# Routed expert passes of a four-layer network: one region of rows per expert for both halves of the tokens, 39 blocks, and a wait for the second scatter at the tenth block

**Trace summary.** The page is one execution under the profiler, slowest core; times in us unless marked ns, Lnnn a source line. Parts: engine busy times, 40 slices in busy tenths (PEclk is TensorE's granted clock), DMA queues, the critical chain, the costliest instruction groups (busy, mean ns, idle before and its releaser), DMA issues. The chain is left out here.

```text
span 5444.5 us, 77705 instructions
## 1 busy us (share of the span) xinstructions
PE 4556.1 (84%) x22659; PEld 3211.4 (59%) x22659; DVE 3580.0 (66%) x8891; ACT 2430.6 (45%) x4874; POOL 1859.8 (34%) x2090
## 2 busy tenths in 40 slices
PE   7789998779989798897979878879797988778793
PEld 3367665348755455785656545546565866566672
DVE  6755665777755555676867666657777875566683
ACT  4644554568844444784434333324434541121452
POOL 0000110233423233432744322224365446445444
PEclk9897997889988788998979899989899998888896
DMA  9091000027700001672000000000001860000583
GB/s 405 29 306 51 0 0 1 15 77 268 254 27 16 9 16 39 223 257 107 21 8 1 1 0 0 0 0 1 1 19 44 266 210 20 12 15 17 185 276 108
DMA packets 133156, 449.80 MB, mean 83 GB/s; under 512 B 27392, under 2 KB 33536, under 8 KB 114736
## 3 DMA queue, kind: packets, MB, share of 16 engines
q1 hardware_dynamic: 73584, 330.78, 17.7%
q0 software_dynamic: 32768, 67.17, 4.2%
q10 hardware_dynamic: 26496, 48.25, 2.3%
HBM read 307.66 MB, written 176.18 MB: 89 GB/s over the span
## 5 line engine op out<-in xcount | busy, mean ns | idle before, releaser
L289 POOL DMA_INDIRECT dispatched<-rows,slots x512 | 505.2, 987 | 540.0 <-DVE block_table L474 224.9
L2782 POOL TENSOR_TENSOR p_keep<-p_z,p_hist 128x32 f32<-128x32 f32 x256 | 64.4, 252 | 810.9 <-ACT p_z L2741 810.9
L2486 POOL TENSOR_TENSOR p_keys<-p_k,k_others 128x512 f32<-128x512 f32 x128 | 141.9, 1145 | 423.2 <-ACT p_k L2428 423.2
L296 POOL DMA_INDIRECT rows<-expert_out,slots x256 | 248.5, 971 | 104.4 <-issue 55.8
L60 PE MATMUL bank<-tri 128*128 128x256 bf16 x1991 | 271.5, 278 | 0.0
L102 PE MATMUL bank<-x_sb,k_first 128*128 (+1 forms) x224 | 142.1, 720 | 89.8 <-PEq L2876 38.9
L60 PEld LDWEIGHTS bank<-tri 128*128 128x128 bf16 x1991 | 202.6, 109 | 19.4
L750 DVE TENSOR_TENSOR p2e_low<-p2e_hid,p2e_high 128x512 fp32r<-128x512 f32 x184 | 126.5, 692 | 78.9 <-ACT p2e_high L698 77.6
L2636 PEld LDWEIGHTS bank<-p_hist,k_others 128*128 128x128 f32 x512 | 85.5, 203 | 156.1 <-DVE p_hist L2815 143.3
L750 DVE TENSOR_TENSOR p3e_low<-p3e_hid,p3e_high 128x512 fp32r<-128x512 f32 x184 | 126.5, 692 | 77.6 <-ACT p3e_high L698 76.3
L2738 ACT ACTIVATE p_r<-bank,b_r 128x32 f32<-128x32 f32 x256 | 73.5, 287 | 220.9 <-PE bank L2636 220.9
(11 more groups left out here) (1300 smaller groups left out, 14775.7 us busy)
## 6 DMA issues: line engine op xcount, KB each, us to landing
p2e_wbuf<-weights SPq DMA_DIRECT2D x46, 1026.5 KB, 5.5
p3e_wbuf<-weights SPq DMA_DIRECT2D x46, 1026.5 KB, 5.7
expert_out<-turned_out ACTq DMA_DIRECT2D x184, 256.0 KB
dispatched<-m_w_high SPq DMA_DIRECT2D x36, 1024.0 KB, 27.3
p6e_wbuf<-weights SPq DMA_DIRECT2D x46, 768.0 KB, 5.5
p7e_wbuf<-weights SPq DMA_DIRECT2D x46, 768.0 KB, 5.8
p2e_xin<-dispatched SPq DMA_DIRECT2D x46, 256.0 KB, 5.3
p3e_xin<-dispatched SPq DMA_DIRECT2D x46, 256.0 KB, 5.5
```

The source lines that it names most:

```text
L289: pool.indirect_dma_start(out=self.disp, out_offset=bass.IndirectOffsetOnAxis(ap=self.slots[:, g, at:at + 1], axis=0), in_=self.rows[:, g ...
L296: pool.indirect_dma_start(out=out, out_offset=None, in_=self.ybuf, in_offset=bass.IndirectOffsetOnAxis(ap=self.slots[:, g, at:at + 1], axi ...
L2486: pool.tensor_tensor(keys[n % 4][:, :, :], one, w["head_keys"][:, :, :], ALU.mult)\
```

**Old kernel.**

| what | value |
|---|---|
| time before, median of 3 | 5440.92 us (5434.79 to 5467.21) |
| the profiled execution: its own time, its span | 5446.61 us, 5444.5 us |
| busy share of the span: PE, VectorE (DVE), ScalarE (ACT), GpSimd (POOL) | 84%, 66%, 45%, 34% |
| first product matmul of a pass, start of the last gate matmul: p2e | 1204.7 us, 1512.9 us |
| the same of p3e | 2202.4 us, 2509.2 us |
| the same of p6e | 4224.9 us, 4469.3 us |
| the same of p7e | 5097.2 us, 5342.4 us |
| load of a block's rows, from issue to landing, median | 5.3 to 5.5 us |
| load of a block's weights, from issue to landing, median | 5.5 to 5.8 us |
| one indirect DMA of the scatter, from issue to landing, median | 2.2 us |

**Computes.**

```python
def _L1_ffn_ref(x, gate_w, gate_b, W1, b1, W2, b2):        # used twice, units of 4 x 128
    gate_logits = xf @ gate_w + gate_b
    top_vals, top_idx = jax.lax.top_k(gate_logits, TOP_K)   # 2 of 8
    top_w = jax.nn.softmax(top_vals, axis=-1)
    ...
        h = jax.nn.silu(xf @ W1e + b1e)                     # 128 -> 512
        y = h @ W2e + b2e                                   # 512 -> 128
        return (acc + we[:, None] * y, None)

def _L3_ffn_ref(x, moe_router, moe_w13, moe_w2):            # used twice, units of 2 x 128
    ...
            w13_out = jax.lax.ragged_dot(x_sort, moe_w13, group_sizes)
            gate, up = jnp.split(w13_out, [MOE_DIM], axis=-1)
            hidden = jax.nn.silu(gate) * up                 # 256 wide
            out_dispatch = jax.lax.ragged_dot(hidden, moe_w2, group_sizes)
            out_flat = jnp.zeros_like(x_flat).at[token_ids_sort].add(out_dispatch * w_sort[:, None], mode='drop')

x = x + 0.5 * ffn(layernorm(x))                             # each of the four uses
```

**Patch.** An expert now has one region of 8192 rows. The rows of the second half begin in it right behind the last row of the first half. The blocks come in three kinds ("segments"): blocks full of rows of the first half (solid), blocks in which the boundary between the halves falls or that the first half fills in part (mixed), and blocks of the second half. There are 39 blocks in all: 32 full ones' worth and up to 7 more.

- The table of the first 9 blocks, all solid, is worked out with the first half's choice, in the part of the network before the pass.
- The table of the other 30 needs the counts of both halves. VectorE works it out in small steps inside the block loop of the pass, two steps per unit of work.
- PE, ScalarE and GpSimd wait at the head of the pass for the second half's slots, no longer for its table.
- The load of the rows of block 9 waits for the whole of the second half's scatter. Before, that wait stood at block 23.
- The eight tiles of the first half are combined after blocks 29, 30, ..., 36.

The core of the diff:

```diff
 CAP = 4096
 GROUPS = 2
 REGION = 9 * CAP
+STRIDE = 2 * CAP
 BLOCK = 512
 NB = 23
+SOLID = 9
+BLOCKS = 39
+SEGMENTS = 24
 HALF = 8
 GC = 4 * HALF
...
             .then_inc(done, 16)
 
     def gather_rest(self, pool):
-        for kk in (GROUPS * NB - 2, GROUPS * NB - 1):
+        for kk in (BLOCKS - 2, BLOCKS - 1):
             pool.wait_ge(*self.stored(kk))
         for i in range(HALF):
             for c in range(4):
...
-                               self.rows.start_row[:, g:g + 1, :].broadcast_to((P, GC, E)), ALU.add))
+        base = self.rows.start_row if g == 0 else self.rows.base
+        dv.tensor_copy(self.cs[:, :, 0], self.cnt_ps)
+        chain(dv.tensor_tensor(pos[:, :, :], self.pfx_ps, base[:, 0:1, :].broadcast_to((P, GC, E)), ALU.add))
         for j, f in enumerate((f1, f2)):
...
-        threshold, upto, number, start = self.rows.tables
-        chain(dv.tensor_copy(cs[:, :, 0], self.cnt_ps))
-        chain(dv.tensor_tensor(ge[:, :, :], cs[:, :, :].broadcast_to((P, E, E)), threshold[:, :, :], ALU.is_gt))
-        chain(dv.tensor_reduce(nb[:, :], ge[:, :, :], AX_X, ALU.add))
-        nb_rows = nb[:, :].rearrange("p (a e) -> p a e", a=1)
...
+    def solid_blocks(self, dv):
...
+        solid, mixed = rows.seg_count[:, 0:E], rows.seg_count[:, E:2 * E]
+        up_to = rows.seg_from[:, 2 * E:3 * E]
+        yield from self.chained(dv, dv.tensor_tensor(rows.base[:, 0, :], cs[:, :, 0], rows.start_row[:, 0, :], ALU.add))
+        yield from self.chained(dv, dv.memset(rows.seg_from[:, 0:E], 0.0))
+        yield from self.chained(dv, dv.tensor_tensor(ge[:, :, :], cs[:, :, :].broadcast_to((P, E, SEGMENTS)), over[:, :, :],
+                                                     ALU.is_gt))
+        yield from self.chained(dv, dv.tensor_reduce(solid, ge[:, :, 16:24], AX_X, ALU.add))
+        yield from self.chained(dv, dv.tensor_reduce(up_to, ge[:, :, 0:16], AX_X, ALU.add))
+        yield from self.chained(dv, dv.tensor_copy(rows.seg_from[:, E:2 * E], solid))
+        yield from self.chained(dv, dv.tensor_tensor(mixed, up_to, solid, ALU.subtract))
+        solid_rows = solid.rearrange("p (a e) -> p a e", a=1)
+        yield from self.chained(dv, dv.tensor_tensor(ge[:, :, 0:E], solid_rows.broadcast_to((P, E, E)),
+                                                     upto[:, 0:E, 0:E], ALU.mult))
+        yield from self.chained(dv, dv.tensor_reduce(end[:, :], ge[:, :, 0:E], AX_X, ALU.add))
...
+        dv.tensor_copy(rows.table[:, 0, 0:SOLID], ek[:, :, 0])
+        dv.tensor_copy(rows.table[:, 1, 0:SOLID], rowf[:, :, 0]).then_inc(self.sg["table_ready"], 1)
+
+    def other_blocks(self, dv):
...
+        yield from self.chained(dv, dv.tensor_tensor(cs[:, :, :], cs[:, :, :], rows.count[:, :, :], ALU.add))
+        yield from self.chained(dv, dv.tensor_tensor(ge[:, :, 0:16], cs[:, :, :].broadcast_to((P, E, 16)), over[:, :, 0:16],
+                                                     ALU.is_gt))
+        yield from self.chained(dv, dv.tensor_reduce(u[:, 0:E], ge[:, :, 0:16], AX_X, ALU.add))
+        yield from self.chained(dv, dv.tensor_tensor(count[:, 2 * E:3 * E], u[:, 0:E], begin[:, 2 * E:3 * E], ALU.subtract))
+        for b in range(2):
+            cut = slice(M // 2 * b, M // 2 * (b + 1))
+            yield from self.chained(dv, dv.tensor_tensor(by_block(part[b], M // 2), across(count, M // 2), upto[:, cut, :],
+                                                         ALU.mult))
+            yield from self.chained(dv, dv.tensor_reduce(end[:, cut], by_block(part[b], M // 2), AX_X, ALU.add))
+        yield from self.chained(dv, dv.tensor_tensor(u[:, :], begin[:, :], end[:, :], ALU.subtract))
+        yield from self.chained(dv, dv.tensor_tensor(u[:, :], u[:, :], count[:, :], ALU.add))
...
+        for b in range(2):
+            cut, of = slice(n // 2 * b, n // 2 * (b + 1)), slice(SOLID + n // 2 * b, SOLID + n // 2 * (b + 1))
+            have, term = by_block(done[b], n // 2), by_block(part[b], n // 2)
+            yield from self.chained(dv, dv.tensor_tensor(have, number[:, of, :].broadcast_to((P, n // 2, M)),
+                                                         across(end, n // 2), ALU.is_ge))
+            yield from self.chained(dv, dv.tensor_tensor(term, have, across(by, n // 2), ALU.mult))
+            yield from self.chained(dv, dv.tensor_reduce(rowf[:, cut, 0], term, AX_X, ALU.add))
+            yield from self.chained(dv, dv.tensor_tensor(term, have, across(seg_expert, n // 2), ALU.mult))
+            yield from self.chained(dv, dv.tensor_reduce(ek[:, cut, 0], term, AX_X, ALU.add))
+        yield from self.chained(dv, dv.tensor_tensor(rowf[:, :, :], rowf[:, :, :], start[:, SOLID:BLOCKS, :], ALU.add))
+        dv.tensor_copy(rows.table[:, 0, SOLID:BLOCKS], ek[:, :, 0])
+        dv.tensor_copy(rows.table[:, 1, SOLID:BLOCKS], rowf[:, :, 0]).then_inc(self.sg["table_ready"], 1)
...
 
         def combine_after(kk):
             i = kk - NB - 6
-            return i // 2 if i >= 0 and i % 2 == 0 and i // 2 < HALF else None
+            return i if 0 <= i < HALF else None
 
         def x_turn_after(m):
             j, at = divmod(m - turn_at, U)
-            return j + 2 if at == 0 and 0 <= j + 2 < GROUPS * NB else None
+            return j + 2 if at == 0 and 0 <= j + 2 < BLOCKS else None
 
...
             choice.turn(pe)
-            pe.wait_ge(sg["table_ready"], 1)
+            pe.wait_ge(sg["slots_ready"], 1)
             for m in range(-U - lag, N):
...
             def store(kk):
-                g, k = divmod(kk, NB)
-                row = ac.value_load(table[0:1, g, 1, k:k + 1], min_val=0, max_val=GROUPS * REGION - BLOCK)
+                if kk == SOLID:
+                    ac.wait_ge(sg["table_ready"], 1)
+                row = ac.value_load(table[0:1, 1, kk:kk + 1], min_val=0, max_val=GROUPS * REGION - BLOCK)
                 ac.wait_ge(sg["y_out"], kk + 1)
                 ac.dma_start(rows.ybuf[bass.ds(row, BLOCK), :].rearrange("(p c) d -> p c d", p=P),
                              yst[kk % 2][:, :, :]).then_inc(rows.moved[f"stored{kk % 2}"], 16)
...
             choice.choose(dv)
+            others = choice.other_blocks(dv)
             for m in range(-U - lag, N):
+                for _ in range(2):
+                    next(others, None)
                 kk, u = divmod(m, U)
                 if m >= U and u == 0:
...
         @block.gpsimd
         def _(pool):
             pool.wait_ge(sg["scaled"], 1)
-            pool.wait_ge(sg["table_ready"], 1)
+            pool.wait_ge(sg["slots_ready"], 1)
             advance_all(rows.scatter(pool, 1))
             for kk in (NB - 2, NB - 1):
                 pool.wait_ge(*rows.stored(kk))
...
 
             def load_weights(kk):
-                g, k = divmod(kk, NB)
-                if kk == NB:
+                if kk == SOLID:
                     sp.wait_ge(sg["table_ready"], 1)
                 if kk >= 4:
                     sp.wait_ge(sg["down_done"], (kk - 3) * U)
                     if moe.bias_at is not None:
                         sp.wait_ge(sg["y_kept"], kk - 3)
-                expert = sp.value_load(table[0:1, g, 0, k:k + 1], min_val=0, max_val=E - 1)
+                expert = sp.value_load(table[0:1, 0, kk:kk + 1], min_val=0, max_val=E - 1)
                 sp.dma_start(wbuf[kk % 4][:, :].bitcast(F32),
                              moe.weights[bass.ds(expert, 1), :, :].rearrange("a p f -> p (a f)"))\
                     .then_inc(sg[f"w_loaded{kk % 4}"], 16)
 
             def load_rows(kk):
-                g, k = divmod(kk, NB)
-                if k == 0:
-                    sp.wait_ge(*rows.scattered(g))
-                    if g == 1:
-                        sp.wait_ge(sg["table_ready"], 1)
+                if kk == 0:
+                    sp.wait_ge(*rows.scattered(0))
+                if kk == SOLID:
+                    sp.wait_ge(*rows.scattered(1))
+                    sp.wait_ge(sg["table_ready"], 1)
                 if kk >= 4:
                     sp.wait_ge(sg["x_turned"], kk - 3)
                 sp.dma_start(xin[kk % 4][:, :, :],
                              rows.disp[bass.ds(row_of(kk), BLOCK), :].rearrange("(p c) d -> p c d", p=P))\
                     .then_inc(sg[f"x_loaded{kk % 4}"], 16)
 
-            last = GROUPS * NB
+            last = BLOCKS
             for kk in range(4):
                 load_weights(kk)
                 load_rows(kk)
             load_rows(4)
             load_rows(5)
             for kk in range(4, last):
-                load_weights(kk)
+                if kk != SOLID - 1:
+                    load_weights(kk)
+                if kk == SOLID - 2:
+                    load_weights(kk + 1)
                 if kk + 2 < last:
                     load_rows(kk + 2)
 
                         norm.centre(dv, T, tile(0))
...
                             routing.choose(dv, norm, lambda: normalise(0, False))
+                            advance_all(routing.solid_blocks(dv))
...
```

(82 more changed lines are left out.)

35 lines of the change are left out of this document (16 added, 19 removed).

**Outcome.** The kernel now needs 1.1% more time.

The changed kernel took 5497.67 us (median of 6 runs, 5493.9 to 5526.77), against 5442.72 us for the kernel before on the same occasions (5417.38 to 5467.21). The ratio is 1.0106, with a 95% interval of 1.008 to 1.0132. The kernel became slower by about 55 us. The profiled execution took 5503.54 us, with a span of 5501.8 us.

A forecast was written before the change was run, and what follows sets the result against it. The prediction took TensorE as busy without a gap inside the passes, except for new waits. Terms gave -9 us each in p2e and p3e, +19 each in p6e and p7e, summing to +20: 5461 us, range 5415 to 5505.

The forecast's parts named there:

- Seven blocks fewer: Steady blocks of the four passes: removing seven saves about 45 us each in p2e and p3e, 35 in p6e and p7e.
- The table out of the head: Head of each pass: leaving the table out removes 3.6 us more per pass.
- A stall of 35 and 48 us: Before block 9, TensorE waits for rows behind the second half's scatter: 35 us in p2e, 48 us in p6e.
- Clock recovery: After the stall in each pass: an estimated 2 us lost while the clock recovers.
- The last tile waits for its gather: End of each pass: the last of eight combines waits for its gather, about 3 us in p2e, 8 in p6e.
- The slower case that I had named: Gathers at 10.5 us a tile hold every combine, some 15 us more per pass: 5520 us; slower by over 1%: 0.14.

The follow-up runs named there:

- all three edits: Changed kernel with 40 of 64 second-half scatter DMAs and one of two gathers a row left out, tiles added one unit after turning: 5230.25 us.

**Why the forecast range held, and which term was too small.**

**The main cause.** The change removes seven of 46 blocks from each pass, worth 159 us by the steady blocks (6.4 and 5.0 us each). It loses practically all of that to a new wait. TensorE is ready to turn the rows of block 9 some 56 us into p2e and 43 us into p6e, but these rows are loaded only when the second half's scatter, 64 indirect DMAs at 1.29 us, has ended 80 to 82 us into the pass. TensorE stood still for 30.5, 31.7, 42.0 and 42.0 us, 146.2 us in all. With 40 of the 64 scatter DMAs left out of the changed kernel, the four passes became 156.9 us shorter and the kernel took 5327.5 us, 1.85% less than before the change. The same cut in the kernel before moved its passes by 0.7 us of 1109.5. So it was the wait and not the traffic. On top of that the tail of the passes, where the tiles of the first half are combined, became 61 us longer, and the table worked out inside the loop comes with another 11 us. The passes were 68.1 us longer in all, and the kernel was 55 us slower where +20 us had been forecast.

**Seven blocks fewer, 45 and 35 us a pass.** This was right. With the wait and the crowded tail both taken away, p2e and p3e were 43.8 and 43.2 us shorter than before the change, and p6e and p7e 40.5 and 41.4 us. In p6e and p7e some 8 us of that are not the missing blocks: a block with a tile took 6.0 us in that kernel, where it had cost 7.1 us before.

**The table out of the head, 3.6 us a pass.** This was right: from the slots to the first low part of the rows it took 5.65 us before and 2.1 us after. But the forecast put the table's steps inside the loop at nothing. VectorE was busy for 19.53 of 20 us there, where it had been for 17.01, and block 8 came 1.7, 1.9, 4.0 and 3.1 us late, 10.7 us together. No run took the steps out, so the cause rests on the busy times and on the delay standing in every changed kernel and in neither version of the kernel before. A good part of the 14.4 us saved in the heads was lost again.

**A stall of 35 and 48 us.** The mechanism and the place were right, the size a little too large: 31 and 42 us. I had TensorE arrive at 53 and 40 us; it arrived at 56 and 43 us, since the first blocks of a pass run slower than the steady ones, in part at half clock (granted clock 0.93 over the first 56 us of p2e, against 1.00 in the steady stretch). I had the rows land at 88 us; TensorE went on at 86 and 85 us. The length of the scatter follows from GpSimd's own rate in the rows: each DMA holds GpSimd for 0.96 us and the next follows 0.30 us later. The Trainium skill, page "DMA: Bandwidth & Descriptors", section "Latency and other measured facts", gives about 1 us to the first byte on GpSimd's path and puts it down to that engine's own emission of the DMA; the 0.96 us for which a DMA holds GpSimd is of that size, while the first byte itself stands in no row here.

**Clock recovery, an estimated 2 us a stall.** This fits. In p6e the granted clock averaged 0.54 over the stall and was 0.50, TensorE's lower level of 1.2 GHz, in the 5 us after it. The first product took 0.78 us and the next 0.63 us; from 5.2 us after the restart they took 0.40 us, at 2.4 GHz. About 5 us at half speed lose an estimated 2.5 us. By the starts of the blocks, the blocks right after the stall took 2.1 us more than their due in p2e and p3e and 2.5 us in p6e and p7e. The Trainium skill, page "TensorE: Matmul & The Clock Gate", section "Part 1: The HAM clock gate", describes these two levels, the lower after idleness; the trace agrees.

**The last tile waits for its gather, by 3 us in p2e and 8 us in p6e.** This term was too small, and in p2e and p3e its mechanism was wrong. Beside the same tiles before the change, the tail cost 19.4 and 19.5 us in p2e and p3e, and 10.7 and 11.6 us in p6e and p7e. (By the start of block 29 the passes were 34.3, 35.7, 48.8 and 47.5 us behind. What the tail cost is the difference of the whole pass less this, plus the seven blocks.) I looked only at GpSimd's rate, 10.5 us for a tile's gathers. In p2e the gathers were not the limit at all: with half of them left out, p2e kept its time within 0.3 us. The limit was an order of work inside the loop. TensorE turns tile t+1 only when VectorE has added tile t to the tokens, because both use one accumulator bank. VectorE did that addition one block after the turning. As long as only every second block had a tile, the addition came a whole block ahead of the next turning. With a tile in every block, both fall into the same unit, TensorE waits 1.8 us there each time, neither engine has a lead on the other any more, and a block takes 10.0 to 12.6 us where 8.0 us would do. With the addition moved forward to one unit after the turning, and nothing else changed, p2e and p3e became 18.3 and 18.5 us shorter and the kernel took 5436.3 us, against 5497.7 us (ratio to the kernel before 1.0021 in place of 1.0106).

In p6e and p7e two limits lay one on the other. Without the early addition, halving the gathers gave 14.3 and 14.2 us. Without the halving, the early addition gave 0.0 us in p6e and lost 0.6 us in p7e. Both together gave 21.8 and 21.5 us, which is more than the tail had cost, because a block with a tile then took 6.0 us, less than the 7.1 us before the change. The gathers, 10.3 us a tile, were the longer of the two waits, and the order of work stood right behind them.

**The sum.** The forecast was +20 us, the measurement +55 us, inside the range of 5415 to 5505 us and in the direction of the forecast. The chance of slower by over 1%, where the ratio of 1.0106 falls, had been put at only 0.14. In the passes the forecast terms add up to +36 us. Against them the tail came out 39 us too small (61 against 22), the table in the loop was missing with 11 us, and the stalls were 20 us too large (146 against 166). Together with 2 us of small change that gives +68 us, as measured. Outside the passes, where the forecast had -16 us, the spans differ by -11 us. So the range held in part by luck: an error in one term took back 20 of the some 50 us that the others missed. The slower case that I had named, gathers that hold back every tile in all four passes for 15 us each, was 60 us more in the tail, where 39 us were missing; it gave 5520 us by a cause that holds in two of the four passes only.

**What to carry to other kernels.**

When work is taken out of a loop, look at what used to run in its shadow: the length of a background transfer against the work that is left ahead of its first consumer gave the stall here to within 4 to 6 us. When work is moved into a loop in small steps, look at how busy their engine already is there. When events move closer together in a software pipeline, check every pair of operations that share a single buffer and write down in which step of each engine's order they stand. Two that used to lie a block apart may now meet in the same step. Here each meeting showed as a wait of 1.8 us and cost 2.0 us, and up to 4.6 us where the clock fell as well. Where two waits overlap, removing one alone may gain nothing, so remove both before you call either harmless.

**What the runs showed of the hardware that I had not expected.**

The part of the program before the first expert pass is nearly the same in all these kernels, but its length differed by over 40 us between executions. The first low part of p2e's rows came at 1203.8 us (before), 1209.5 us (after), 1184.7 us (24 scatter DMAs) and 1167.8 us (all three edits). Windows of the stretch from 300 to 1000 us, first of the kernel after, then of the one with all three edits, show the granted clock as the third number from the end, 0.89 and 0.96:

```profile
300.00:1000.00 700.00, 659.37 (x3629) 454.14 (x3629) 412.58 (x1708) 339.01 (x1169) 64.57 (x255) 0.89 0.19 59
```

```profile
300.00:1000.00 700.00, 644.73 (x3727) 431.67 (x3724) 443.33 (x1771) 360.07 (x1200) 63.92 (x254) 0.96 0.20 60
```

In the same 700 us the second execution got through 98 more matmuls. What sets the clock there was not tried. Because of this spread the lengths of the four passes, which repeat within about 2 us where an edit doesn't touch them, were a better measure of these edits than the whole time.

In the tail of p2e the clock fell although TensorE never waited longer than 1.8 us at a time. Windows over three of the blocks with a tile after the change, with the columns as above:

```profile
1469.40:1479.40 10.00, 7.32 (x36) 5.68 (x36) 6.27 (x12) 6.37 (x13) 7.87 (x8) 1.00 0.59 202
1489.40:1502.10 12.70, 10.02 (x36) 7.95 (x37) 6.27 (x12) 6.37 (x13) 9.96 (x10) 0.77 0.44 149
1502.10:1513.70 11.60, 8.89 (x36) 7.07 (x37) 6.27 (x12) 6.37 (x13) 0.72 (x1) 0.85 0.29 115
```

All three hold the same 36 matmuls. The block of 10.0 us ran at a granted clock of 1.00, so its 2.0 us over the 8.0 us of a block without the wait come from the lost lead alone. The blocks of 12.6 and 11.6 us ran at 0.77 and 0.85, partly at the lower level; the turnings at 1489.5 and 1502.1 us took 1.08 and 1.04 us in place of 0.6. Over the seven intervals between the turnings of p2e that makes 14 us for the lost lead and 5.7 us for the clock. Before each fall TensorE had run blocks of 10.0 us with 7.3 us busy. The fall is not tied to one place: in p3e of the kernel with 24 scatter DMAs, six intervals of 10.0 us came ahead of the only one of 12.6 us. With the early addition and the halved gathers together, all seven intervals took 8.0 us.
